# Layer 4: combining gathered expert rows tile by tile, and a later place for one norm

## What was changed

Each token tile gets a gather semaphore of its own, and the gathers are issued tile by tile, both experts' rows of a tile together. `combine` handles one tile: it waits for that tile's two gathers, adds them one after the other, and takes the tile's statistics at once. The four combinations of a sequence stand at four successive steps: row steps 25 to 28 for sequence 0 (before: all at 28), units 4 to 7 for sequence 1 (before: all at 6, with the statistics). The norm of sequence 1 (`norm_apply`) stands behind the scaling of an older unit in step 7 (before: ahead of the scores of step 7).

```diff
-               28: (lambda: do("combine", 0), lambda: norm_stats(4, 0)), 29: (lambda: norm_apply(4, 0),),
+               25: (lambda: do("combine", 0, 0),), 26: (lambda: do("combine", 0, 1),), 27: (lambda: do("combine", 0, 2),),
+               28: (lambda: do("combine", 0, 3), lambda: norm_stats(4, 0)), 29: (lambda: norm_apply(4, 0),),
...
-    small_attention(4, {0: (lambda: do("rows_back", 1),), 6: (lambda: do("combine", 1), lambda: norm_stats(4, 1)),
-                        7: (lambda: norm_apply(4, 1),),
+    small_attention(4, {0: (lambda: do("rows_back", 1),), 4: (lambda: do("combine", 1, 0),), 5: (lambda: do("combine", 1, 1),),
+                        6: (lambda: do("combine", 1, 2),), 7: (lambda: do("combine", 1, 3), lambda: norm_stats(4, 1)),
...
-                        20: (lambda: do("global_net", 0, 3, None), lambda: cycle(0, 3))})
+                        20: (lambda: do("global_net", 0, 3, None), lambda: cycle(0, 3))},
+                    {7: (lambda: norm_apply(4, 1),)})
...
-                for n in range(2 * NT):
+                for n in (r * NT + t for t in range(NT) for r in range(2)):
                     nc.gpsimd.indirect_dma_start(back[s][:, 128 * n:128 * n + 128], None, dram[f"outs{s}"],
-                                                 bass.IndirectOffsetOnAxis(ap=row_at[:, s, n:n + 1], axis=0)).then_inc(gathered[s].sem, 16)
+                                                 bass.IndirectOffsetOnAxis(ap=row_at[:, s, n:n + 1], axis=0)).then_inc(gathered[s][n % NT].sem, 16)
...
-                if l % 2:
+                if l % 2 or l == 4:
                     dve.wait_ge(*stats_ready.at(l, s, NT - 1))
...
-            def combine(s):
-                dve.wait_ge(gathered[s].sem, it[0] * 128 + 128)
-                for n in range(2 * NT):
-                    ins = v.scalar_tensor_tensor(x[:, s, n % NT, :], back[s][:, 128 * n:128 * n + 128], plc[:, s, 48 + n:49 + n],
-                                                 x[:, s, n % NT, :], ALU.mult, ALU.add)
-                    if n % NT == NT - 1:
-                        link(ins)
+            def combine(s, t):
+                dve.wait_ge(gathered[s][t].sem, it[0] * 32 + 32)
+                for n in (t, NT + t):
+                    link(v.scalar_tensor_tensor(x[:, s, t, :], back[s][:, 128 * n:128 * n + 128], plc[:, s, 48 + n:49 + n],
+                                                x[:, s, t, :], ALU.mult, ALU.add))
+                v.bn_stats(stat[:, s, t, :], x[:, s, t, :]).then_inc(*stats_ready.mark(4, s, t))
```

More of the change, by code:

```diff
@@ L649, in program @@
         rows_known = signal("rows_known")
-        gathered = [signal(f"gathered_{s}") for s in range(NS)]
+        gathered = [[signal(f"gathered_{s}_{t}") for t in range(NT)] for s in range(NS)]
         high_part = signal("high_part")
@@ L746, in pair_moves @@
                 sp.wait_ge(*tensor_did("ro", len(ROWS3) - 1))
-                sp.wait_ge(gathered[NS - 1].sem, it[0] * 128 + 128)
+                for t in range(NT):
+                    sp.wait_ge(gathered[NS - 1][t].sem, it[0] * 32 + 32)
                 sp.dma_start(moe[:], dram["w_moe3"]).then_inc(loaded_moe.sem, 16)
```

## The computation

```python
def _L1_ffn_ref(x, gate_w, fc_w, proj_w):          # layer 3
    xt = x.reshape(-1, d)
    gates = jax.nn.softmax(xt @ gate_w, axis=-1)
    top_v, top_i = jax.lax.top_k(gates, K)         # K = 2
    top_v = top_v / jnp.sum(top_v, axis=-1, keepdims=True)
    h = jax.nn.gelu(jnp.einsum('nd,edf->enf', xt, fc_w), approximate=False)
    eo = jnp.einsum('enf,efd->end', h, proj_w)
    sel = jnp.take_along_axis(jnp.swapaxes(eo, 0, 1), top_i[:, :, None], axis=1)
    return jnp.sum(sel * top_v[:, :, None], axis=1).reshape(orig_shape)
...
x = x + jnp.tanh(g_ffn[1]) * _L1_ffn_ref(_layernorm(x, axis=-1), ...)
x = x + jnp.tanh(g_xattn[2]) * _L2_xattn_ref(_layernorm(x, axis=-1), ctx_1024, ...)   # layer 4
```

## Where the time went without the edit

| | before |
|---|---|
| median of 3 runs | 1406.57 us (1400.63 to 1407.8) |
| profiled execution | 1400.12 us, span 1398.3 us |
| TensorE busy | 1277.0 us (91%) |
| VectorE busy | 786.9 us (56%) |
| ScalarE busy | 705.8 us (50%) |
| GpSimd busy | 205.5 us (15%) |
| chain that ended last | PE 67%, DVE 15%, ACT 7%, issue 4%, POOL 3%, DMA 3% |

### One profiled run, no edit

How to read it: one execution, slowest core, us unless ns; L and a number is a source line. 1 busy time by engine, 2 the same in 40 slices (tenths; PEclk the granted TensorE clock), 3 DMA queues, 4 the chain that set the end, 5 groups by cost and what they waited for, 6 DMA issues and landing times.

```text
span 1398.3 us, 24369 instructions
## 1 busy us (share of the span) xinstructions
PE 1277.0 (91%) x9050; PEld 1133.7 (81%) x9050; DVE 786.9 (56%) x2139; ACT 705.8 (50%) x1490; POOL 205.5 (15%) x196
## 2 busy tenths in 40 slices
PE   5898899999998988999987988999999988899998
PEld 4697689999996766879955967999999877587898
DVE  6675555666327647653357836556743366486522
ACT  5663465656533364445447535556463335545443
POOL 1054100002232002000012620000203220110000
PEclk9999999999999999999999999999999989999999
DMA  7000000004573000000000000000228430000000
GB/s 279 1 1 1 1 1 1 2 1 165 174 256 130 24 1 5 1 1 16 1 16 1 1 1 0 2 1 1 101 80 282 150 136 1 1 1 1 1 8 9
DMA packets 30530, 64.94 MB, mean 46 GB/s; under 512 B 3374, under 2 KB 19024, under 8 KB 29648
## 3 DMA queue, kind: packets, MB, share of 16 engines
q1 hardware_dynamic: 15728, 49.56, 10.0%
q10 hardware_dynamic: 12640, 9.62, 2.1%
q0 software_dynamic: 2048, 4.20, 0.9%
HBM read 54.33 MB, written 9.04 MB: 45 GB/s over the span
## 4 chain that ended last, share of the span: by engine, by line
PE 67%; DVE 15%; ACT 7%; issue 4%; POOL 3%; DMA 3%; SPq 0%; DVEq 0%; ACTq 0%; POOLq 0%
PE psum L795 58%; PE psum L842 9%; ACT probs L1214 2%; DVE xn L1587 2%; DVE probs L1731 2%; DMA arenaA<-rows_dram 1%; DVE query_parts L1829 1%; ACT arenaB L1214 1%; POOL rs L1461 1%; POOL rows_dram L1499 1%; POOL arenaA L1507 1%; ACT query_parts L1214 1%; DVE arenaC L1639 1%; ACT arenaA L1214 1%; DMA rows_dram<-xn,row_at 1%
## 5 line engine op out<-in xcount | busy, mean ns | idle before, releaser
L1214 ACT ACTIVATE arenaB<-psum 128x512 f32<-128x512 f32 x448 | 168.2, 427 | 105.9 <-PE psum L842 104.9
L1214 ACT ACTIVATE arenaA<-psum,vec 128x512 f32<-128x512 f32 (+1 forms) x208 | 125.4, 615 | 153.1 <-PE psum L795 152.6
L795 PE MATMUL psum<-arenaD,arenaB 128*128 128x128 f32 (+2 forms) x1440 | 186.8, 279 | 7.4 <-ACT arenaB L1214 7.4
L795 PE MATMUL psum<-moe,arenaA 128*128 128x128 f32 x1504 | 187.2, 279 | 3.3 <-DVE gt L1760 1.6
L795 PEld LDWEIGHTS psum<-arenaD,arenaB 128*128 128x128 f32 (+1 forms) x1440 | 177.6, 196 | 12.8 <-ACT arenaB L1214 11.8
L795 PEld LDWEIGHTS psum<-moe,arenaA 128*128 128x128 f32 x1504 | 180.7, 196 | 8.4 <-issue 3.8
L1214 ACT ACTIVATE probs<-probs,nmax 128x589 f32<-128x589 f32 x128 | 100.9, 789 | 152.8 <-DVEq L1734 152.6
L842 PE MATMUL psum<-w_first,probs 128*128 128x128 f32 (+2 forms) x1120 | 161.2, 275 | 9.3 <-ACT arenaB L1214 6.9
L1461 POOL TENSOR_TENSOR rs<-ve,half_power 128x4 f32<-128x4 f32 x36 | 37.4, 1039 | 787.4 <-DVE ve L1569 783.6
L842 PEld LDWEIGHTS psum<-w_first,probs 128*128 128x128 f32 (+2 forms) x1120 | 131.9, 144 | 16.6 <-DVE probs L1742 5.6
L1731 DVE CUSTOM_DVE_ANT_0 probs<-psum,shift 128x589 f32<-128x589 f32 x128 | 98.6, 771 | 82.4 <-PE psum L795 80.1
(11 more groups left out here) (224 smaller groups left out, 2041.8 us busy)
## 6 DMA issues: line engine op xcount, KB each, us to landing
moe<-in_w_moe_dram SPq DMA_DIRECT2D x60, 512.0 KB, 5.4
moe<-in_w_moe_dram SPq DMA_DIRECT2D x2, 4096.0 KB, 12.5
moe<-in_w_folds_dram SPq DMA_DIRECT2D x3, 1024.0 KB, 10.6
outs_dram<-arenaC ACTq DMA_DIRECT2D x8, 384.0 KB, 5.6
rows_dram<-arenaB SPq DMA_DIRECT2D x2, 960.0 KB, 12.8
arenaA<-rows_dram SPq DMA_DIRECT2D x2, 768.0 KB, 5.7
arenaA<-rows_dram ACTq DMA_DIRECT2D x2, 768.0 KB, 10.4
w_l<-in_w_l_dram ACTq DMA_DIRECT2D x1, 1500.0 KB, 15.9
```

The source lines that it names most:

```text
L795: return nc.tensor.matmul(out, lhsT, rhs, start=start, stop=stop, skip_group_check=shared)
L1214: return nc.scalar.activation(out, in_, func, **kw)
```

## Expected

The prediction took TensorE, 91% busy, to bound the kernel, idling here for VectorE. Its terms, 2.2 + 6.6 + 3.0 + 2.6 - 1.6 = 12.8 us, gave 1393.5 us, range 1385 to 1401.

## On the chip

New time over old: 0.986, so faster.

| | before | after |
|---|---|---|
| median of 4 runs | 1403.6 us (1399.84 to 1407.8) | 1383.66 us (1381.16 to 1387.58) |
| profiled execution | 1400.12 us, span 1398.3 us | 1383.16 us, span 1381.3 us |
| TensorE busy | 1277.0 us | 1267.0 us |
| VectorE busy | 786.9 us | 788.2 us |
| mean granted clock of TensorE | 0.983 | 0.991 |

The ratio is 0.986, with a 95% interval of 0.9818 to 0.9902: 19.9 us less by the medians, 13.8 to 25.5 us by the interval. The forecast of 1393.5 us was too small a gain, and its range ended at 1385. It started from the median of three runs, 1406.57 us; a fourth run brought that median to 1403.6, so 3.0 of the 9.8 us between forecast and measured time are that of the starting point and not of the change.

The account below looks back on a forecast made before the run.

Parts of the forecast that it names:

- dearer combinations: Sequence 1's linked combinations run one by one on VectorE: 4.0 us instead of 3.2, 0.8 us lost in each pass.
- the clock's term: Behind sequence 1's stall, a short stall avoids TensorE's lower clock: 3.0 us at second-pass transposes, 1.3 us per pass at products.
- the term for the waits: At sequence 1's combinations, unit 6's scaling starts earlier and TensorE's wait shrinks: 2 x 3.3 = 6.6 us, less 1.6.
- Sequence 0's share: Tiles 0 to 2 combine in VectorE's idle time in row steps; TensorE's 1.12 us wait goes in both passes: 2.2 us.
- 0.6 us of wait left: At sequence 1's combinations, the estimated rest of TensorE's wait once unit 6's scaling starts earlier.
- the scaling of unit 6: VectorE's scaling behind sequence 1's combinations, its maximum at 449.27 before; forecast to start near 446.0.
- The feared side: Late tile: VectorE waits ahead of units 4, 5, 6, TensorE starves three times at lower clock; 1412 us, slower 0.04.

## Review

### Why the prediction was wrong in its size

**The step that failed.** The forecast added up 2.2 us for sequence 0, 6.6 - 1.6 = 5.0 us for shorter waits at sequence 1 less dearer combinations, and 5.6 us for TensorE's clock, 12.8 us in all; the medians lie 19.9 us apart. As far as the runs show, the step that failed is the size of the clock's term: filling the wait, with nothing else changed, gave 7.7 us, with an interval of 4.8 to 10.8. In the term for the waits a step was missing, though its sum came out near. A rest of 3.5 us is accounted for by no run, and its cause stays open.

**The main cause.** Before, one pile of VectorE work (eight combinations and their statistics) stood ahead of the subtraction and the scaling that TensorE needed next, and the norm ahead of the subtraction and the scaling after those. TensorE idled 3.91 and 3.78 us in the two passes, and its products behind the wait ran at the lower clock for a part or all of the next 10 us (mean granted clock 0.83 and 0.50). After, the longest of these waits is 1.42 us and the granted clock of that part is 1.00. From unit 7's scores to unit 8's the two passes took 17.74 + 20.58 = 38.32 us before and 13.49 + 13.50 = 26.99 us after, 11.3 us of the 17.0 us that lie between the two profiled spans. With TensorE kept busy by 32 idle transposes in the wait, and nothing else changed, the same part took 16.56 us in both passes. So of the 11.3 us, 38.32 - 33.12 = 5.2 us were the clock in these executions, and 33.12 - 26.99 = 6.1 us the shorter waits.

**Sequence 0's share: right.** The forecast was 2.2 us for a wait of 1.12 us in each pass. The waits are gone. From the first gather of sequence 0 to the first of sequence 1 the second pass is 1.3 us shorter (31.53 to 30.22), which makes an estimated 2.6 us in both; in the first pass (34.99 to 31.46) the lower clock in the execution before is mixed in.

**The shorter waits at sequence 1: near in sum, with a step missing.** Against the forecast's 5.0 us the runs give 6.1. But it credited the split of the combinations alone. With the split made and the norm left at the head of step 7, VectorE waited 1.17 us for GpSimd and spent 1.11 us on the norm, TensorE's wait moved one unit on and was 3.70 us long, and the part from unit 7's scores to unit 8's still took 18.83 and 17.42 us, 2.1 us less than before in both passes, where the forecast had 5.0 + 5.6 = 10.6. With the norm moved and the combinations left together it took 19.68 and 20.02 us. Only both together gave 13.5 us, so that the sum came near is in part luck. The forecast also had 0.6 us of wait left; 0.15 us and a second one of 1.42 us were left. It spoke of the scaling of unit 6 and put it near 446.0, 0.8 us ahead of unit 7's scores (446.79). What TensorE waits for is the scaling of unit 3, done in step 6 behind unit 6's maximum, and it came 0.85 us behind the start of unit 7's scores (446.75 against 445.90).

**The clock: the term that was mis-sized.** The forecast's 5.6 us were read from one execution in which the first pass came off lightly. For that execution they were near: the clock cost 5.2 us there. Over the runs, the idle transposes alone made the kernel 7.7 us faster by the ratio (4.8 to 10.8 us, an interval that still holds 5.6). Two more things say that the execution was a mild one. Among six stalls of 3.55 to 3.91 us with the combinations together, in three kernels, five were followed by a part of 19.66 to 20.58 us from unit 7's scores to unit 8's; only the first pass of the profiled kernel before took 17.74 us, and that pass was the forecast's yardstick for an almost unharmed one. And the mean granted clock was 0.983 in that execution, but 0.975 to 0.981 in ten later timed runs of the same kernel. As the granted clock in these traces is either 0.50 or 1.00 at any moment, and values between are means over a stretch, an estimate of the time at the lower level is 2 x (1 - granted clock) x span: 48 us in the profiled execution and 61 us in the mean of the ten runs, against 38 us in seven runs with the wait filled and 31 us in four runs of the changed kernel. With 7.7 us in its place the sum is 2.6 + 6.1 + 7.7 = 16.4 us, inside the measured 13.8 to 25.5 us.

**What is left.** Of the 7.1 us by which the forecast fell short of 19.9, 2.1 are the clock's, 1.1 the waits', 0.4 sequence 0's, and 19.9 - 16.4 = 3.5 us are left. Of the 17.0 us between the two profiled spans, 17.0 - 2.6 - 11.3 = 3.1 us come from elsewhere, mostly from places whose instructions are the same in both kernels, and not only in favour of the change. The first gather of sequence 0 started at 398.94 us before and at 401.60 us after, 2.7 us against it; between the two sequences' first gathers in the first pass the change gained 2.2 us beyond the 1.3; and from unit 8's scores to the second pass's first gather it gained 3.5 us (621.08 to 617.62). In each of these places TensorE was at the lower clock for longer in one execution than in the other. Timelines of PE in layer 7, of the kernel before and then of the changed one, show the same 32 products behind the same wait:

```profile
621.83 5.44 PE L795 MATMUL psum<-moe,arenaA 128*128 128x128 f32 x32 [0.79 <-DVE gt L1760]
```

```profile
616.76 3.81 PE L798 MATMUL psum<-moe,arenaA 128*128 128x128 f32 x32 [0.79 <-DVE gt L1763]
```

With the idle transposes in layer 4 and none of the change they also took 3.81 us. With only sequence 0's combinations spread they took 3.81 us, with that and the norm's new place 5.44 us, and with both sequences' combinations spread and the norm in its old place 5.44 us. So this does not follow the change. With sequence 0's combinations spread alone the kernel took 1393.71 us in its one timed run though the changed parts together gained only 2.6 - 1.8 = 0.8 us; it had the luck of the same places. That the 3.5 us left over are such chance was argued from these traces, not tried by itself; the sum without them lies inside the measured interval.

**The feared side**, a tile that lands late and leaves TensorE waiting at three units in turn, did not come: no combination waited for a gather.

The Trainium skill, "TensorE: Matmul & The Clock Gate", section "What's actually happening", has the clock low by default and released by activity, and calls the number of slow products variable from run to run. The trace agrees: the granted clock was 0.50 behind an idle wait, 1.00 with the wait filled, and with stalls of 3.55 to 3.91 us the part from unit 7's scores to unit 8's took from 17.74 to 20.58 us.

### What to carry to other kernels

Where a busy engine waits for one that has a pile of other work ahead of the result, follow what the pile turns into: splitting it here only moved the wait by one unit, until the last piece, a norm for which VectorE itself waited on GpSimd, went behind the urgent work too. Price a stall of TensorE with its aftermath, and take the price from several stalls; one gentle case in one profile (a part that took 17.74 us where five others of the kind took about 20) can undersize it. Filling the wait with idle products is a cheap test of how much of the loss is clock.

### What the runs showed of the hardware that was not expected

Waits of about one length were followed by the lower clock or not. At the start of sequence 1's row steps in the first pass, where both kernels do the same, TensorE waited 2.67 us for loaded rows in the kernel before, and 3.01 us in the changed one. Busy time by stretch of the kernel before, then of the changed one (the number behind GpSimd's is the granted clock: 0.50, 0.89, then 1.00 twice):

```profile
395.00:400.00 5.00, 4.80 (x22) 4.43 (x23) 0.00 (x0) 1.52 (x5) 1.03 (x1) 0.50 0.34 100
400.00:405.00 5.00, 5.00 (x42) 5.00 (x42) 0.58 (x2) 2.08 (x5) 3.81 (x4) 0.89 0.49 137
```

```profile
395.00:400.00 5.00, 1.75 (x14) 1.55 (x15) 0.00 (x0) 0.59 (x3) 0.21 (x1) 1.00 0.97 298
400.00:405.00 5.00, 5.00 (x47) 5.00 (x46) 0.58 (x2) 2.72 (x7) 2.79 (x3) 1.00 0.34 85
```

A wait behind every combination on VectorE does not look free. Eight combinations and four statistics with a wait after every four combinations took 3.22 us (445.41 to 448.63) in the kernel before. With a wait behind each combination, in the kernel that has the norm's new place but sequence 1's combinations together, they took 3.96 us (448.33 to 452.29), 0.74 us more for the same twelve instructions. Their order differs too, tile by tile, so the waits' share was not measured by itself. The Trainium skill, "VectorE: DVE Perf Modes", section "The DRAIN you can't avoid", measured no extra cost for a semaphore after each of eight chained copies. Here the trace differs, with 0.74 us more in a tile-by-tile order, and the measurement decides. In the changed kernel this cost of 0.2 us for a tile does not show ahead of units 4 and 5, as VectorE had idled 0.91 and 0.65 us there in the kernel before.
